# Graph-convolution steps on one core: row tiles for the Theta and 16-row products, and a new order of the products

### Which function is being tuned?

```python
lhs2 = jnp.einsum('bnft,t->bnf', x_tat, W1) @ W2
rhs2 = jnp.einsum('f,bnft->btn', W3, x_tat)
prod2 = jnp.einsum('bnt,btm->bnm', lhs2, rhs2)          # the 16-row product
S = jnp.einsum('kj,bij->bik', V_s, jax.nn.sigmoid(prod2 + b_s))
S = _col_softmax(S)
for k in range(cheb.shape[0]):                           # 3
    r = jnp.einsum('mn,bmn,bmft->bnft', cheb[k], S, x)
    out = out + jnp.einsum('bnft,fo->bnot', r, Theta[k]) # the kernel applies Theta to x first
sg = jax.nn.relu(out)
tc = conv_1x3_over_t(sg, tw) + tb
y = jax.nn.relu(rw @ x + rb + tc)
mu, var = mean and variance of y over the channels
return (y - mu) / jnp.sqrt(var + 1e-05) * gamma + beta
...
logits = _ln_t(tokens) @ router_w                        # the router, 8 experts
```

### Which lines change?

- Theta: each product of 128 rows and 384 columns becomes two of 64 rows and 192 columns (the non-zero blocks of thB), in row groups 0 and 64, with results in banks 2 and 3. All eight of a step are issued in two groups of four.
- 16-row product: its two halves take their operands at partitions 0 and 32 and go to banks 1 and 5. For that the staged factors have seven blocks of 16 columns, two of them copies, and the factor product has 112 result rows, not 48.
- TensorE's order: one half of Theta ahead of the time convolution, the other behind it, none later; token transposes ahead of the mean; router behind the mean; then factors, variance, 16-row product.
- ScalarE copies z earlier in part, and its copies, normalisation and square follow that order. VectorE runs its Chebyshev products around the centring, and adds the bias of the 16-row product within the chain of the inverse root.
- The subtraction for the low part of the weights moves from VectorE to GpSimd, which stages the factors after it, once the same step's factor product is done.

```diff
--- before.py
+++ after.py
@@ -50,7 +50,7 @@
 WCH = 8
 XTAIL = 3 * 512
 WORK = 15360 - XTAIL
-POOL_SET = 11
+POOL_SET = 10
 RSQRT_MAGIC = float(0x5F3759DF)
 
 
@@ -116,7 +116,7 @@
         rwB = carve(P)
         twD, twA, twB = carve(P), carve(P), carve(P)
         qq = carve((B + 1) * 64).rearrange("p (b m h t) -> p b m h t", b=B + 1, m=2, h=2)
-        qqs = [carve(96).rearrange("p (h m t) -> p h m t", h=2, m=3) for _ in range(2)]
+        qqs = carve(224).rearrange("p (h m t) -> p h m t", h=2, m=7)
         mu0, rs0, nmr0 = carve(2 * B), carve(2 * B), carve(2 * B)
         xn = [carve(512).rearrange("p (h n) -> p h n", h=2) for _ in range(2)]
         stage = [carve(512), carve(512), cst[:, 0:512], carve(512)]
@@ -396,12 +396,19 @@
                 last.then_inc(s_ee, 1)
 
 
-            def z_part(f, q, nt, h):
-
-                if nt == 1:
-                    pe.wait_ge(s_zc, 4 * f + h + 1)
-                pe.matmul(bank[2 + h][:, 0:KC * P], xn[q][:, h, nt * P:(nt + 1) * P], thB,
-                          start=True, stop=True).then_inc(s_z, 1)
+            thq = thB.rearrange("p (k r c) -> p k r c", k=KC, r=2)
+
+            def z_part(f, q, nt):
+
+                for h in range(2):
+                    for r in range(2):
+                        if nt == 1 and h == 0:
+                            pe.wait_ge(s_zc, 4 * f + r + 1)
+                        zp = bank[2 + r][:, h * KC * 64:(h + 1) * KC * 64].rearrange("p (k c) -> p k c", k=KC)
+                        last = pe.matmul(zp, xn[q][64 * r:64 * r + 64, h, nt * P:(nt + 1) * P],
+                                         thq[64 * r:64 * r + 64, :, r, :], start=True, stop=True)
+                        if h == 1:
+                            last.then_inc(s_z, 1)
 
             def step(f, q):
                 a, f, k, d = batches(f)
@@ -415,7 +422,7 @@
                             last = pe.matmul(bank[1][:, nt * N:(nt + 1) * N], vs[:, jt, nt * P:(nt + 1) * P],
                                              sig[:, jt * N:(jt + 1) * N], start=(jt == 0), stop=(jt == 1))
                     last.then_inc(s_lg, 1)
-                    z_part(f, q, 0, 0)
+                    z_part(f, q, 0)
                 if k is not None:
 
                     pe.wait_ge(s_sg, k + 1)
@@ -426,7 +433,8 @@
                         last = pe.matmul(yp, twA if h == 0 else twB, sg[:, 1 - h, :], start=False, stop=True)
                     last.then_inc(s_y, 1)
                 if f is not None:
-                    z_part(f, q, 0, 1)
+                    z_part(f, q, 1)
+                if f is not None:
 
                     pe.wait_ge(s_p, f + 1)
                     for mt in range(2):
@@ -434,6 +442,16 @@
                             last = pe.transpose(bank[0][:, mt * N + nt * P:mt * N + (nt + 1) * P],
                                                 prob[:, nt, mt * P:(mt + 1) * P], ident)
                     last.then_inc(s_st, 1)
+                if f is not None:
+                    pe.wait_ge(s_ex, f + 1)
+                if d is not None:
+
+                    pe.wait_ge(s_tn, d + 1)
+                    for c in range(2):
+                        for h in range(2):
+                            last = pe.transpose(bank[1][:, c * N + h * P:c * N + (h + 1) * P],
+                                                rows[q][:, h, 0, c * P:(c + 1) * P], ident)
+                    last.then_inc(s_tt, 1)
                 if k is not None:
 
                     pe.wait_ge(s_yc, k + 1)
@@ -442,24 +460,6 @@
                     for h in range(2):
                         last = pe.matmul(bank[6][:, 0:N], const("avg"), y[:, h, :], start=(h == 0), stop=(h == 1))
                     last.then_inc(s_mean, 1)
-                if f is not None:
-                    pe.wait_ge(s_ex, f + 1)
-                if d is not None:
-
-                    pe.wait_ge(s_tn, d + 1)
-                    for c in range(2):
-                        for h in range(2):
-                            last = pe.transpose(bank[1][:, c * N + h * P:c * N + (h + 1) * P],
-                                                rows[q][:, h, 0, c * P:(c + 1) * P], ident)
-                    last.then_inc(s_tt, 1)
-                if a is not None:
-
-                    pe.wait_ge(s_xn, a + 1)
-                    pe.wait_ge(s_qs, a + 1)
-                    for h in range(2):
-                        last = pe.matmul(bank[5][0:3 * T, 0:N], qqs[p][:, h].rearrange("p m t -> p (m t)"), xn[p][:, h, :],
-                                         start=(h == 0), stop=(h == 1))
-                    last.then_inc(s_lr, 1)
                 if d is not None:
 
                     pe.wait_ge(s_ttc, d + 1)
@@ -469,16 +469,14 @@
                             last = pe.matmul(bank[7][:, 2 * C + h * E:2 * C + (h + 1) * E], tnT[:, c, h * P:(h + 1) * P],
                                              rt[:, c, :], start=(c == 0), stop=(c == 1))
                     last.then_inc(s_rl, 1)
-                if f is not None:
-                    z_part(f, q, 1, 0)
-                    z_part(f, q, 1, 1)
                 if a is not None:
 
-                    pe.wait_ge(s_lrc, a + 1)
-                    for jt in range(2):
-                        last = pe.matmul(bank[1][:, jt * N:(jt + 1) * N], lr[0:T, 1, jt * P:(jt + 1) * P], lr[0:T, 0, :],
-                                         start=True, stop=True)
-                    last.then_inc(s_pr, 1)
+                    pe.wait_ge(s_xn, a + 1)
+                    pe.wait_ge(s_qs, a + 1)
+                    for h in range(2):
+                        last = pe.matmul(bank[5][0:7 * T, 0:N], qqs[:, h].rearrange("p m t -> p (m t)"), xn[p][:, h, :],
+                                         start=(h == 0), stop=(h == 1))
+                    last.then_inc(s_lr, 1)
                 if k is not None:
 
                     pe.wait_ge(s_sq, k + 1)
@@ -490,6 +488,14 @@
                                              const("avgsel"), start=(h == 0), stop=(h == 1))
                     last.then_inc(s_var, 1)
 
+                if a is not None:
+
+                    pe.wait_ge(s_lrc, a + 1)
+                    for jt in range(2):
+                        at = slice(2 * T * jt, 2 * T * jt + T)
+                        last = pe.matmul(bank[1 if jt == 0 else 5][:, 0:N], lr[at, 1, jt * P:(jt + 1) * P], lr[at, 0, :],
+                                         start=True, stop=True)
+                    last.then_inc(s_pr, 1)
                 def gconv(h, parts):
 
                     for n in parts:
@@ -615,9 +621,10 @@
                 act.wait_ge(s_wst[j], 16 * (f + 1))
                 act.activation(whi_f[:, bass.ds((4 * f + j) * 512, 512)], stage[j], ACT.Copy).then_inc(s_whi, 1)
 
-            def z_copy(f, nt, h):
-                act.wait_ge(s_z, 4 * f + 2 * nt + h + 1)
-                act.activation(z[:, nt, h].rearrange("p k c -> p (k c)"), bank[2 + h][:, 0:KC * P], ACT.Copy).then_inc(s_zc, 1)
+            def z_copy(f, nt, r):
+                act.wait_ge(s_z, 4 * f + 2 * nt + r + 1)
+                zr = z[:, nt].rearrange("p h k c -> p (h k) c")[:, :, 64 * r:64 * r + 64]
+                act.activation(zr, bank[2 + r][:, 0:KC * P].rearrange("p (g c) -> p g c", c=64), ACT.Copy).then_inc(s_zc, 1)
 
             def step(f, q):
                 a, f, k, d = batches(f)
@@ -626,31 +633,30 @@
                     act.wait_ge(s_out, k + 1)
                     act.activation(sg.rearrange("p h n -> p (h n)"), bank[4][:], ACT.Relu).then_inc(s_sg, 1)
                 if f is not None:
+                    z_copy(f, 0, 0)
+                    z_copy(f, 0, 1)
                     act.wait_ge(s_nm, f + 1)
                     for nt in range(2):
                         last = act.activation(prob[:, nt, :], bank[1][:, nt * N:(nt + 1) * N], ACT.Exp,
                                               bias=negmx[:, nt:nt + 1], scale=0.5, accum_out=esum[:, nt:nt + 1])
                     last.then_inc(s_ex, 1)
-                    z_copy(f, 0, 0)
                 if k is not None:
                     act.wait_ge(s_y, k + 1)
                     act.activation(y.rearrange("p h n -> p (h n)"), bank[5][:], ACT.Relu, bias=biasT).then_inc(s_yc, 1)
-                if f is not None:
-                    z_copy(f, 0, 1)
-                if a is not None:
-                    normalise(xn[p], a).then_inc(s_xn, 1)
                 if d is not None:
                     act.wait_ge(s_tt, d + 1)
                     act.activation(tnT.rearrange("p d k -> p (d k)"), bank[1][:], ACT.Copy).then_inc(s_ttc, 1)
                 if a is not None:
-                    act.wait_ge(s_lr, a + 1)
-                    act.activation(lr[0:T, 0, :], bank[5][0:T, 0:N], ACT.Copy)
-                    act.activation(lr[0:T, 1, :], bank[5][2 * T:3 * T, 0:N], ACT.Copy).then_inc(s_lrc, 1)
+                    normalise(xn[p], a).then_inc(s_xn, 1)
                 if k is not None:
                     act.wait_ge(s_cen, k + 1)
```

(112 more changed lines are left out.)

### What does the profiler show before the change?

The page is one execution under the profiler, slowest core; times in us unless marked ns, Lnnn a source line. Parts: engine busy times, 40 slices in busy tenths (PEclk is TensorE's granted clock), DMA queues, the critical chain, the costliest instruction groups (busy, mean ns, idle before and its releaser), DMA issues.

```text
span 835.7 us, 19527 instructions
## 1 busy us (share of the span) xinstructions
PE 736.1 (88%) x5289; PEld 612.5 (73%) x5290; DVE 592.4 (71%) x1925; ACT 424.4 (51%) x1063; POOL 240.5 (29%) x234
## 2 busy tenths in 40 slices
PE   1759999999999999931989999999999999998772
PEld 1646777777777777721779899998998899986562
DVE  6943788878888888864367777777777777776453
ACT  2415555555565556411645556666555555564450
POOL 4300022222233222233023333333333333333222
PEclk9879999999999999975899999999999999999887
DMA  9000233322323342215724565555454555446441
GB/s 329 22 27 1 75 93 113 99 88 88 101 91 108 105 121 93 89 55 176 96 41 76 83 89 88 88 79 87 82 86 84 85 85 84 78 88 88 66 65 20
DMA packets 59447, 73.40 MB, mean 88 GB/s; under 512 B 4945, under 2 KB 48977, under 8 KB 59281
## 3 DMA queue, kind: packets, MB, share of 16 engines
q1 hardware_dynamic: 44928, 53.77, 28.0%
q0 software_dynamic: 13392, 18.10, 12.3%
q10 hardware_dynamic: 1088, 1.07, 0.4%
HBM read 48.24 MB, written 24.68 MB: 87 GB/s over the span
## 4 chain that ended last, share of the span: by engine, by line
PE 46%; issue 31%; POOL 8%; DVE 7%; DMA 5%; DVEq 1%; POOLq 1%; ACT 0%; SPq 0%; ACTq 0%
PE bank L562 21%; PE bank L579 21%; POOL xbuf L1157 7%; PE bank L535 2%; DMA o<-work 2%; DVE work L754 2%; DMA o<-wlo_x,work 1%; DMA wlo_x<-xin 1%; DVE work L730 1%; DMA work<-xbuf 1%; POOL work L1192 0%; POOL work L1145 0%; PE bank L415 0%; DVE work L1109 0%; PE bank L460 0%
## 5 line engine op out<-in xcount | busy, mean ns | idle before, releaser
L698 ACT ACTIVATE work<-bank,cst 128x256 bf16<-128x256 f32 (+1 forms) x312 | 156.3, 501 | 173.7 <-PE bank L562 173.7
L579 PE MATMUL bank<-whi,work 128*128 x1136 | 194.6, 278 | 6.7 <-issue 4.9
L562 PE MATMUL bank<-wlo_x,whi 128*128 128x256 bf16 (+1 forms) x1248 | 195.3, 266 | 0.1
L562 PE MATMUL bank<-wlo_x 128*128 128x256 bf16 (+1 forms) x624 | 162.2, 266 | 0.0
L579 PE MATMUL bank<-wlo_x,work 128*128 x568 | 157.6, 277 | 0.0
L699 ACT ACTIVATE bank<-bank,cst 128x256 f32<-128x256 f32 (+1 forms) x312 | 149.9, 480 | 0.0
L1085 DVE TENSOR_TENSOR work<-bank,work 128x512 bf16<-128x512 f32 (+1 forms) x156 | 96.3, 639 | 55.2 <-ACT bank L699 55.0
L579 PEld LDWEIGHTS bank<-whi,work 128*128 128x128 bf16 x1136 | 112.3, 100 | 23.9 <-issue 9.5
L562 PEld LDWEIGHTS bank<-wlo_x,whi 128*128 x1248 | 117.6, 99 | 15.2 <-issue 0.4
L496 PE MATMUL bank<-work 128*128 128x256 f32 x384 | 90.5, 386 | 0.0
L1192 POOL TENSOR_TENSOR work<-work,mvh 128x2 f32<-128x2 f32 (+1 forms) x39 | 31.9, 817 | 195.8 <-DVE work L1103 172.8
(11 more groups left out here) (199 smaller groups left out, 1179.7 us busy)
## 6 DMA issues: line engine op xcount, KB each, us to landing
work<-ebc SPq DMA_DIRECT2D x39, 384.0 KB, 7.0
work<-wall SPq DMA_DIRECT2D x48, 256.0 KB, 3.1
work<-xbuf SPq DMA_DIRECT2D x35, 260.0 KB, 2.7
wlo_x<-xin SPq DMA_DIRECT2D x4, 1024.0 KB, 11.5
cst<-wall SPq DMA_DIRECT2D x16, 256.0 KB, 3.2
o<-wlo_x SPq DMA_DIRECT2D x16, 256.0 KB, 2.2
cst<-pack SPq DMA_DIRECT2D x1, 2033.0 KB, 13.3
xbuf<-pad ACTq DMA_DIRECT2D x4, 260.0 KB, 3.9
```

The costliest lines, as they stand in the source:

```text
L562: last = pe.matmul(hp, wt[:, col:col + P], xt[q][:, d, 0:w], start=(n == 0), stop=(n == 5))
L579: last = pe.matmul(bank[6 + a][:, 0:N], ht[p][:, c, a * P:(a + 1) * P], wt[:, col:col + N], start=(n == 0), stop=(n == 3 * FC - 1))
L698: act.activation(hhi[q][:, c, 0:w], hp, ACT.Gelu, bias=b)
```

### How fast was the old version?

| | before |
|---|---|
| median of 3 runs | 834.83 us (834.04 to 835.14) |
| profiled execution, its own time / span | 837.63 us / 835.7 us |
| PE, PEld busy | 736.1 us (88%), 612.5 us (73%) |
| DVE, ACT, POOL busy | 592.4 us (71%), 424.4 us (51%), 240.5 us (29%) |
| mean granted clock of TensorE | 0.945 |

### What happened to the run time?

New time over old: 0.9855, so faster.

| | before | after |
|---|---|---|
| median, first comparison | 834.79 us (834.04 to 835.14, 4 runs) | 822.25 us (820.72 to 825.28, 4 runs) |
| ratio, 95% interval | | 0.9855 (0.9827 to 0.9884) |
| median, second comparison | 831.08 us (828.07 to 835.6, 13 runs) | 822.61 us (821.62 to 822.86, 4 runs) |
| ratio, 95% interval | | 0.9894 (0.9867 to 0.9921) |
| profiled execution, its own time / span | 837.63 / 835.7 us | 822.31 / 820.5 us |

The account below looks back on a forecast made before the run. TensorE's own queue was taken to bound the convolution steps: 18.63 - 0.7 - 0.4 - 0.2 + 0.4 = 17.7 us, about 0.9 us less a step, 14 us over 16 steps. Forecast 821 us, range 812 to 831.

Parts of the forecast that it names:

- Theta in row tiles: Theta products on TensorE in each convolution step: split into 64-row halves, 2.6 us becomes an estimated 1.9 us, gaining 0.7 us.
- 16-row product: Pair of 16-row products on TensorE: in two row groups and two banks, 1.06 us becomes 0.65 us, gaining 0.4 us.
- Given back by ScalarE: ScalarE's two Theta copies, 0.49 us each, follow a longer chain before the graph convolution: 0.4 us new TensorE idle time.
- Order: Router and variance products on TensorE keep their length; placing them elsewhere fills waits, bringing perhaps 0.2 us a step.
- VectorE: this step: VectorE loses four subtractions of 0.69 us a step; it is not the bound, and GpSimd has room for them.
- the four terms: Per convolution step: Theta -0.7, 16-row pair -0.4, product placement -0.2, ScalarE copies +0.4 us; 18.63 becomes 17.7 us.
- The other side: Row-group products do not overlap; loads and later copies add 0.3 us a step, kernel 840 us; slower given 0.08.

### Why was the prediction right, and which of its terms were not?

**The cause of the gain.** A convolution step is bound by TensorE's own queue, and at full clock the change shortens a step from 18.61 to 17.58 us, by 1.03 us. About half of it, 0.53 us, hangs on the row tiles for Theta: with the Theta products made whole again, and all else left as changed, a step took 18.11 us. That kernel took 834.74 us against 833.34 us for the kernel before beside it. So without these tiles nothing is left of the gain (822.25 against 834.79 us): the other 0.50 us a step, 7 us over 14 steps, is eaten by falls of TensorE's clock in five of them. The gain needs the freed VectorE as well: with the weight subtraction back there the kernel took 832.92 us, also no gain.

**Theta in row tiles: right, but not for the reason given.** The prediction put a step's Theta work at 1.9 us after 2.6 us, a gain of 0.7 us, with the weight loads as the bound at 0.12 us each. It is 1.70 us, two groups of 0.85 us, against 2.58 us for whole products in the same places: 0.88 us. The loads were not the bound: eight of them show as 0.63 us in a group of 0.85 us. Of the 0.88 us 0.35 us is lost at the changes between whole and tiled products, for which the prediction had no term: from start to start the logits took 0.09 us longer than with whole products, the time convolution 0.21 us and the transposes 0.05 us. That leaves the 0.53 us. "TensorEngine Tiling (Array Packing)" of the Trainium skill, section "Key Properties", says that a change of tiling mode drains the engine and that tiles work independently; both agree with these lines, the gaps of about 0.1 us and eight instructions in 0.85 us.

**16-row product: about right.** 0.4 us was forecast. The pair took 1.06 us before and 0.89 us after, up to the graph convolution, but 0.20 us of that is the new wait for ScalarE's Theta copy. Without it the pair takes 0.69 us, 0.37 us less. No run took these tiles alone, so this is read from the rows and not shown by an experiment.

**Given back by ScalarE: oversized.** Idle time of 0.4 us was forecast, 0.20 us shown.

**Order: undersized.** 0.2 us was forecast; 0.33 us is left of the 1.03 us after the three terms above. Nearly all of it lies in the Theta products: from start to start the four took 2.90 us in the old places (0.65, 0.79 and twice 0.73) and 2.58 us, still whole, in the new ones. The one of 0.79 us had covered a wait: VectorE's scaling of the softmax ended at 230.33 and the transposes that read it began at 230.38. Timeline of the kernel before:

```profile
229.69 0.64 DVE L955 TENSOR_SCALAR work<-work 128x256 f32<-128x256 f32 x2
230.38 0.66 PE L434 MATMUL bank<-cst,work 128*128 128x128 f32 x4
```

The last two stood ahead of the 16-row product; with unused whole products added in the new order, the one ahead of the 16-row product took longer too (0.61 against 0.43 us), so the excess may be the change to 16 rows and not a wait.

The sum of the four terms was -0.9 us a step; measured -1.03 us at full clock.

**VectorE: this step was wrong.** Four subtractions a step move from VectorE to GpSimd, and the prediction called this relief worth nothing ("it is not the bound"). In the shorter step it is worth 0.8 to 0.9 us: with four subtractions of 0.7 us put back, VectorE began the chain for the inverse root 1.2 us after the variance was ready, TensorE waited 0.59 us for its end, and steps took 18.4 to 18.6 us. The busy share (71% over the span) hid this, as what counts is how soon VectorE is free once the variance is there.

**The clock: missed altogether.** TensorE's granted clock stayed at 1.00 in all steady steps before. After, it fell to 0.5 for about 3.4 us in three of 14 steps of one profile and four of another, and a 17.58 us step became 19.2 to 19.4 us: 5.0 us in the first profile (3 x 1.67 us), 6.8 us in the second. In the first step it cost 1 to 3 us more. In the old order a whole Theta group, 1.5 us of full streaming, stood between router and 16-row product. The new order puts router, factors, variance and 16-row product in one run, and the clock fell in its last product or up to 0.4 us behind it. Two full products of 0.43 us, one between factors and variance and one between variance and 16-row product, removed every dip in 14 steps; a single one behind the run did not. So the dips hang on what TensorE does in this run. Whether the place or the number of the added products decides was not tried. With whole Theta products the dips were there too, so the tiles as such are not their cause; tiles alone in the old order, where the late Theta group shrinks from 1.47 to 0.85 us, brought them as well and made the kernel slower than before, 839.73 us. "TensorE: Matmul & The Clock Gate" of the Trainium skill, Part 1, says that the gate goes by how busy the array has recently been. The trace agrees in so far as the clock fell behind sparse products, though TensorE's line shows hardly any idle time there (1.96 of 2 us busy at one fall).

**Why the number came out all the same.** 821 us was forecast, 822.25 us measured, and that is in part luck. The forecast gain of 14 us was to come from the convolution steps. At full clock they would have brought 14.3 us, but the dips took 5.0 and 6.8 us of it, so 14 steps brought 9.3 and 7.5 us in two pairs of profiles, and the first step lost 3.1 and 1.0 us. From the start to the first expert product the gain was 6.3 and 7.8 us, about half of what was forecast. The rest, 8.9 and 2.9 us, lies in the expert phase, whose code is the same. So two things that the prediction did not have nearly cancel.

Part of that rest can be read. In the kernel before TensorE stood idle for 3.3 us at 418 us with no releaser, and the clock was at 0.5 behind it. In its second profile it waited again at the same place, the 141st matmul row of the phase. The first profile, then the second:

```profile
421.31 0.28 PE L579 MATMUL bank<-whi,work 128*128 x1 [3.29 <-issue]
```

```profile
420.24 0.39 PE L579 MATMUL bank<-whi,work 128*128 x1 [3.16 <-issue]
```

The kernel with whole Theta products has 2.3 us of it one row earlier, and the profiles of the five other kernels, six in all, have none. So this idle time goes with the kernel and not with one execution, and with the low clock behind it (3.4 us at half speed, an estimated 1.7 us) it is enough for the 2.9 us of the second pair. It went away with the change, but it is no part of the forecast mechanism; even the kernel before with the tiles alone is free of it. What brings it was not tried. The expert phase took 435.6 and 431.1 us in the kernel before, 426.6 to 429.4 us in six profiles of the changed kernel and its variants, and 428.9 us in the kernel before with the tiles alone; why the first profile was 4.5 us longer than the second stays open.

**The other side that it named**, products in different row groups that do not overlap, did not happen: eight tiled instructions took 0.85 us where whole products took 1.29 us. The real danger was the clock: with tiles alone it made the kernel 1.0% slower.

### What carries over to other kernels?

A queue of TensorE that is full can still be thin. Before products are packed or moved, look for where the sparse ones (in this kernel few columns or few rows) will then stand side by side, and try to keep products that have to be done anyway, and fill the array, between them; look at the granted clock by stretches, for a dip of 3.4 us costs 1.7 us, more than the whole change saved in that step. Filling the run with unused products is no cure here: it removed the dips, and the kernel took 825.52 us where the changed one took 822.61 us. When the bound engine's step gets shorter, look again at every chain that was just in time, by when its engine becomes free and not by its busy share. And when a time comes out as forecast, compare it phase by phase: here part of the gain lay where nothing had been changed.

### What did the runs show of the hardware?

- Products of 64 rows in two row groups, results in two banks, overlap: eight fp32 instructions of 192 columns in 0.85 us, where whole products took 1.29 us. Changing between whole and tiled products cost 0.05 to 0.11 us each time.
- The granted clock fell to 0.5 in stretches where TensorE's line shows it nearly fully busy (1.96 of 2 us), in or right behind a run of sparse products, and stayed there for 3.4 us; two full products of 0.43 us within the run kept it at 1.00 for 14 steps (253 us).
- A subtraction of 128 x 512 fp32 took 1.16 us on GpSimd and 0.69 us on VectorE; in the changed kernel no wait of TensorE in a full-clock step is for GpSimd.
- In two profiles of one kernel TensorE stood idle for 3.2 to 3.3 us at the same instruction with no releaser; six profiles of five other kernels with the same code in that phase have no such gap.
